# A four-layer graph network on one core: four score tiles, values ahead of places, 16 units beside the search, and row sums on ScalarE

## The diff under test

Scores are kept for four tiles (two more lie in the area of an operand that is idle in the search). For the last four tiles all values are found first, the steps that need only values follow, and then come the four places. The high and low parts of the last operand are made for all eight blocks behind the search and no longer within it. Sixteen units stand beside the search, one in each of tiles 8 to 23, where there were 34, 17 of them behind the scores of the last tile; the other 112 follow the search, the first 18 whole, then every second one split. Of the rows of `adj` eight pieces of 1024 columns (in blocks 2 to 6) are loaded a second time by rows, by GpSimd's queue, and added up by ScalarE with an accumulating copy; VectorE leaves out the 32 units that they cover. The plan may split more units of layer 0 in the time that it reckons free on VectorE. The order of ScalarE's steps in the search stays.

```diff
+PIECE = 1024
+ROW_PIECES = ((), (), (2,), (2, 3), (2, 3), (2, 3), (3,), ())
-LAST_US, NEAR_US, NEAR_FIRST = 1.7, 5.37, 5.0
-UNITS_A_TILE, UNITS_AHEAD = 3.0, 16
-SPLIT_EVERY = 2
+LAST_US, NEAR_US, NEAR_FIRST = 1.7, 5.37, 37
+UNITS_A_TILE, UNITS_AHEAD = 3.0, 0
+BESIDE, WHOLE_FIRST, SPLIT_OF = 16, 18, (1, 0)
...
+        for b in range(NB):
+            parts = [(b, n, c) for n in range(TPB) for c in range(len(ROW_PIECES[b]))]
+            for i, part in enumerate(parts):
+                self.row_sums[b * UNITS + (2 * i + 1) * UNITS // (2 * len(parts))] = part
...
-        for c in range(28):
-            v = self.last_visit(c % 2, ended[c // 2], False)
-            at = 8 + c // 3 * 4 + c % 3
-            self.beside.setdefault(at if at < NT - 2 else NT - 1, []).append(v)
-        for u in ended[:6]:
-            self.beside[NT - 1].append(self.last_visit(2, u, False))
+        for c in range(BESIDE):
+            self.beside.setdefault(8 + c, []).append(self.last_visit(c % 2, ended[c // 2], False))
         self.search_end = len(self.visits)
-        for b in range(2):
-            for u in ended[-HALVES:]:
+        for u in ended[BESIDE // 2:]:
+            for b in range(2):
                 self.last_visit(b, u, False)
         for b in range(2, NB):
             for u in range(UNITS):
-                if b > 2 or u not in ended[:6]:
-                    self.last_visit(b, u, u % SPLIT_EVERY == SPLIT_EVERY // 2)
+                k = len(self.visits) - self.search_end
+                self.last_visit(b, u, k >= WHOLE_FIRST and SPLIT_OF[k % len(SPLIT_OF)])
...
+    def by_columns(self, b, u):
+        return u * UK * P // PIECE not in ROW_PIECES[b]
...
-                self.vector_us = max(self.vector_us, self.us - 4 * VECTOR_US) + VECTOR_US
+                self.vector_us = max(self.vector_us, self.us - 4 * VECTOR_US)
+                self.vector_us += self.by_columns(b, kb * HALVES + half) * VECTOR_US
                 split = split or b > 0 and self.vector_us + VECTOR_US <= self.us + SPLIT_US + BEHIND_US
...
-        scores = [at("scores0", [P, N], fp32, hi_at), at("scores1", [P, N], fp32, even + 16384)]
+        scores = [at("scores0", [P, N], fp32, hi_at), at("scores1", [P, N], fp32, even + 16384),
+                  at("scores2", [P, N], fp32, odd_at), at("scores3", [P, N], fp32, odd_at + 16384)]
...
+            def add_piece(b, n, c):
+                i = pieces.index((b, n, c))
+                act.wait_ge(row_loaded[i % 2], 16 * (i // 2 + 1))
+                f(row_piece[:, i % 2, :], row_piece[:, i % 2, :], ACT.Copy,
+                  accum_out=row_sum[:, b, n, c:c + 1]).then_inc(row_summed, 1)
...
             def pair_out(i):
                 t = seek[i]
-                if i >= 2:
-                    act.wait_ge(scanned, i - 1)
+                if i >= 4:
+                    act.wait_ge(scanned, i - 3)
...
-                act.wait_ge(last_ready, m + 1)
-                f(flat(G_hi[1], b), flat(G_last, b), ACT.Copy).then_inc(lasthi_ready, 1)
...
             act.wait_ge(scanned, NT)
+            act.wait_ge(last_ready, NB)
+            for b in range(NB):
+                f(flat(G_hi[1], b), flat(G_last, b), ACT.Copy).then_inc(lasthi_ready, 1)
...
             for v in PLAN.visits[UNITS:PLAN.rows_end]:
-                if v.feeds[0] == 0:
+                if v.feeds[0] == 0 and PLAN.by_columns(v.b, v.u):
                     add_unit(v)
...
-            for i in range(NT - 2):
+            for i in range(NT - TPB):
                 scan(i)
...
-                elif i >= TPB:
-                    last_rest(i // TPB - 1)
             m = NB - 1
+            scan_values(NT - 4)
+            new_degrees(m - 1)
+            scan_values(NT - 3)
+            new_inverse(m - 1)
             scan_values(NT - 2)
             scan_values(NT - 1)
             clamp(m)
             new_degrees(m)
             new_inverse(m)
-            scan_places(NT - 2)
-            scan_places(NT - 1)
-            last_rest(m - 1)
-            last_rest(m)
+            for i in range(NT - TPB, NT):
+                scan_places(i)
+            for b in range(NB):
+                last_rest(b)
...
+            for i, (b, n, c) in enumerate(pieces):
+                if i < 2:
+                    pool.wait_ge(used, b * UNITS - SLOTS)
+                else:
+                    pool.wait_ge(row_summed, i - 1)
+                pool.dma_start(row_piece[:, i % 2, :], rows_in[b, n, ROW_PIECES[b][c], :, :]).then_inc(row_loaded[i % 2], 16)
```

More of the change, by code:

```diff
@@ L102, in __init__ @@
         self.place(0.0, flush=True)
+        self.sum_count, self.row_sums, n = {}, {}, 0
+        for v in self.visits[:NB * UNITS]:
+            self.sum_count[v.n], n = n, n + self.by_columns(v.b, v.u)
+        self.sum_count[NB * UNITS] = n
+        for b in range(NB):
+            parts = [(b, n, c) for n in range(TPB) for c in range(len(ROW_PIECES[b]))]
+            for i, part in enumerate(parts):
+                self.row_sums[b * UNITS + (2 * i + 1) * UNITS // (2 * len(parts))] = part
         ended = [b * HALVES + half for b in sorted(range(NB), key=lambda b: self.rank[3, b]) for half in range(HALVES)]
         self.beside = {}
-        for c in range(28):
-            v = self.last_visit(c % 2, ended[c // 2], False)
-            at = 8 + c // 3 * 4 + c % 3
-            self.beside.setdefault(at if at < NT - 2 else NT - 1, []).append(v)
-        for u in ended[:6]:
-            self.beside[NT - 1].append(self.last_visit(2, u, False))
+        for c in range(BESIDE):
+            self.beside.setdefault(8 + c, []).append(self.last_visit(c % 2, ended[c // 2], False))
         self.search_end = len(self.visits)
-        for b in range(2):
-            for u in ended[-HALVES:]:
+        for u in ended[BESIDE // 2:]:
+            for b in range(2):
                 self.last_visit(b, u, False)
@@ L119, in __init__ @@
             for u in range(UNITS):
-                if b > 2 or u not in ended[:6]:
-                    self.last_visit(b, u, u % SPLIT_EVERY == SPLIT_EVERY // 2)
+                k = len(self.visits) - self.search_end
+                self.last_visit(b, u, k >= WHOLE_FIRST and SPLIT_OF[k % len(SPLIT_OF)])
+        self.out_at = {self.spans[4, b, 4][1] + 4: b for b in range(NB - 1)}
+        self.turn_at = {self.spans[4, b, 4][1] + 5: b for b in range(NB - 1)}
         opened = sorted(self.spans, key=lambda g: (self.spans[g][0], g[0]))
@@ L130, in __init__ @@
             if t % TPB == TPB - 1:
-                at = min(max(at, self.search_end + 13, self.spans[4, t // TPB, 4][1] + 8), len(self.visits))
+                at = min(max(at, self.spans[4, t // TPB, 4][1] + 8), len(self.visits))
                 self.rows_due.setdefault(at, []).append(t // TPB)
@@ L225, in settle, with gnn_stack @@
         self.eng.wait_ge(self.sem, self.n)
-def gnn_stack(nc, x_in, at_in, pack_in, scaled_rows, out):
+def gnn_stack(nc, x_in, at_in, rows_in, pack_in, scaled_rows, out):
     fp32, bf16, u32, r32 = mybir.dt.float32, mybir.dt.bfloat16, mybir.dt.uint32, mybir.dt.float32r
@@ L281, in gnn_stack @@
         sq_aug = at("sq_aug", [P, NB, BLK], r32, sums_at)
+        row_piece = at("row_piece", [P, 2, PIECE], fp32, sums_at + 8192)
         gate_r, new, gate_z, cand = (colsum[:, i, :] for i in range(4))
@@ L292, in gnn_stack @@
         degree = sb("degree", [P, NB, TPB])
+        row_sum = sb("row_sum", [P, NB, TPB, 2])
         deg_pair = sb("deg_pair", [P, 2, TPB])
@@ L325, in gnn_stack @@
         at_loaded = [sem(f"at_loaded{s}") for s in range(SLOTS)]
-        used, summed = sem("used"), sem("summed")
+        used, summed, row_summed = sem("used"), sem("summed"), sem("row_summed")
+        row_loaded = [sem(f"row_loaded{i}") for i in range(2)]
         upper_ready, lower_ready = sem("upper_ready"), sem("lower_ready")
@@ L362, in gnn_stack @@
         row_end = lambda p, b: PLAN.spans[p, b, p][1] + 1
+        pieces = [(b, n, c) for b in range(NB) for n in range(TPB) for c in range(len(ROW_PIECES[b]))]
         slot_of = lambda v: PLAN.split_count[v.n] % STAGED
@@ L388, in load_unit @@
                     sp.wait_ge(used, v.n - SLOTS + 1)
-                    if v.n - SLOTS < NB * UNITS:
-                        sp.wait_ge(summed, v.n - SLOTS + 1)
+                    before = PLAN.visits[v.n - SLOTS]
+                    if before.n < NB * UNITS and PLAN.by_columns(before.b, before.u):
+                        sp.wait_ge(summed, PLAN.sum_count[before.n] + 1)
                 sp.dma_start(ring[:, s, :, :], at_in[v.b, v.u, :, :, :]).then_inc(at_loaded[s], 16)
@@ L441, in operand_of @@
                 else:
-                    pe.wait_ge(lastlo_ready if v.split else last_ready, nth_in(3, kb))
+                    pe.wait_ge(last_ready, nth_in(3, kb))
+                    if v.split:
+                        pe.wait_ge(lastlo_ready, kb + 1)
             def visit(v):
@@ L662, in _ @@
                 for v in PLAN.beside.get(i, ()):
-                    if v.b == 2:
```

(44 more changed lines are left out.)

## The program it belongs to

```python
h = relu(layernorm(x)); x = x + relu(concat(h, adj @ h) @ W.T + b)                  # layer 0
h = relu(layernorm(x)); x = x + unit_rows(norm(adj + I) @ h @ W.T + b)              # layer 1: rsqrt of row sums
h = relu(layernorm(x)); x = x + gru(relu(adj @ h @ Wm.T + bm), h)                   # layer 2
h = relu(layernorm(x))                                                              # layer 3
d = 1 / sqrt(adj.sum(-1));  z = leaky_relu(d * (adj @ (d * h)) @ W1 + b1)
S = exp(-sqrt(max(sq_i + sq_j - 2 z @ z.T, 0) + 1e-10) / 2), the 4 largest of each row kept
A2 = S + adj;  d2 = 1 / sqrt(A2.sum(-1));  x = x + d2 * (A2 @ (d2 * h)) @ W2 + b2
```

## Where the time went without the edit

| | |
|---|---|
| median of three runs | 1369.27 us |
| profiled execution: its time, its span | 1368.41 us, 1366.5 us |
| busy in the span: PE, DVE, ACT, POOL | 1313.5, 1129.6, 795.4, 134.2 us |
| chain that ended last, by engine | PE 66%, DVE 29%, ACT 2%, issue 2% |
| stretch 60 to 330 us (layer 0): PE, DVE, ACT busy of 270; traffic | 268.21, 240.57, 95.71 us; 217 GB/s |
| stretch 902 to 1156 us (search): PE, DVE, ACT busy of 254 | 241.29, 252.83, 149.75 us |
| stretch 1156 to 1367 us: PE, DVE, ACT, POOL busy of 211 | 199.86, 134.41, 152.76, 125.22 us |
| search, one tile: values (MAX8), places (FIND_INDEX8) | 4.415 us, 4.419 us |
| granted clock | 0.996 |

### Profiler output for the unedited kernel

One profiled execution on the slowest core, in us unless ns is written; L12 is line 12 of the kernel. 1 busy time (PEld: TensorE's weight loads), 2 busy tenths in 40 slices (PEclk: granted clock), 3 DMA queues, 4 the chain that ended last, 5 costly groups with the idle time before them and its releaser, 6 DMA issues.

```text
span 1366.5 us, 15557 instructions
## 1 busy us (share of the span) xinstructions
PE 1313.5 (96%) x5452; PEld 960.5 (70%) x5452; DVE 1129.6 (83%) x1538; ACT 795.4 (58%) x1173; POOL 134.2 (10%) x146
## 2 busy tenths in 40 slices
PE   7999999999899999999999999998999999999997
PEld 4556677778777875778777777876677777656664
DVE  8998889988999797767664898769999999845665
ACT  2322233446666587766555678655666565568885
POOL 0000000000000000000000100000000000077775
PEclk9999999999999999999999999999999999999999
DMA  9777766557876695566555889910111111499996
GB/s 354 232 261 243 233 203 209 190 185 244 298 265 227 192 352 170 192 225 204 190 186 172 306 285 321 350 58 1 39 54 54 54 39 54 156 354 385 383 383 231
DMA packets 82862, 291.49 MB, mean 213 GB/s; under 512 B 10849, under 2 KB 10977, under 8 KB 82785
## 3 DMA queue, kind: packets, MB, share of 16 engines
q1 hardware_dynamic: 78048, 280.01, 59.5%
q0 software_dynamic: 4736, 10.49, 2.3%
HBM read 286.27 MB, written 4.19 MB: 213 GB/s over the span
## 4 chain that ended last, share of the span: by engine, by line
PE 66%; DVE 29%; ACT 2%; issue 2%; DMA 0%; SPq 0%; ACTq 0%; DVEq 0%
PE ps L469 15%; PE ps L464 14%; PE ps L466 14%; PE ps L465 13%; DVE best_at L1187 9%; DVE rows_T L1183 9%; DVE A_lo L1111 5%; PE ps L539 1%; PE ps L567 1%; PE ps L568 1%; PE ps L502 1%; PE ps L508 1%; DVE hn L966 1%; PE ps L526 1%; DVE stats L951 1%
## 5 line engine op out<-in xcount | busy, mean ns | idle before, releaser
L679 ACT ACTIVATE A_hi<-ring 128x1024 fp32r<-128x1024 f32 x378 | 390.3, 1055 | 104.5 <-PE ps L466 91.9
L1111 DVE TENSOR_TENSOR A_lo<-ring,A_hi 128x1024 fp32r<-128x1024 f32 x333 | 395.7, 1218 | 55.3 <-ACT A_hi L679 53.0
L464 PE MATMUL ps<-A_hi,G_odd_hi 128*128 128x512 f32 x602 | 256.2, 426 | 2.1 <-DVE A_lo L1111 2.1
L466 PE MATMUL ps<-A_hi,G_odd_lo 128*128 128x512 f32 x602 | 235.9, 392 | 0.0
L465 PE MATMUL ps<-A_lo,G_odd_hi 128*128 128x512 f32 x602 | 234.8, 390 | 0.0
L679 ACT ACTIVATE scores<-ps,neg_sq 128x1024 f32<-128x1024 f32 x128 | 137.4, 1112 | 51.6 <-PE ps L640 33.8
L464 PE MATMUL ps<-A_hi,G_even_hi 128*128 128x512 f32 x386 | 162.7, 421 | 0.2 <-DVE A_lo L1111 0.2
L469 PE MATMUL ps<-ring,G_last 128*128 128x512 f32 x332 | 152.5, 592 | 0.0
L466 PE MATMUL ps<-A_hi,G_even_lo 128*128 128x512 f32 x386 | 150.7, 391 | 0.0
L465 PE MATMUL ps<-A_lo,G_even_hi 128*128 128x512 f32 x386 | 150.3, 389 | 0.0
L1183 DVE MAX8 rows_T<-scores 128x8 f32<-128x4096 f32 x32 | 141.3, 4415 | 7.3 <-ACT scores L679 7.3
(11 more groups left out here) (136 smaller groups left out, 1516.1 us busy)
## 6 DMA issues: line engine op xcount, KB each, us to landing
ring<-adj_t SPq DMA_DIRECT2D x524, 512.0 KB, 4.8
X<-x_rows SPq DMA_DIRECT2D x8, 256.0 KB, 7.0
scaled_rows<-G_last POOLq DMA_DIRECT2D x8, 256.0 KB, 2.7
landing<-scaled_rows,best_at POOLq DMA_INDIRECT x128, 5.4
out_rows<-X SPq DMA_DIRECT2D x8, 256.0 KB, 5.7
pack<-packed SPq DMA_DIRECT2D x1, 836.0 KB, 14.7
pack<-packed SPq DMA_DIRECT2D x1, 192.0 KB, 3.5
```

Source lines behind the costliest of these rows:

```text
L464: mm(acc, G_hi[odd][:, kb, t, :], hi, start=start, stop=False)
L466: done = mm(acc, G_lo[odd][:, kb, t, :], hi, start=False, stop=stop)
L679: return nc.scalar.activation(out_ap, in_ap, func, **k)
L1111: v_.tensor_tensor(A_lo[:, s, :, :], ring[:, s, :, :], hi, ALU.subtract).then_inc(lower_ready, 1)
```

## Expected

The prediction took TensorE as almost never idle in the first layer and VectorE as the search's limit, about 8.9 us a tile. Terms -8 - 4 - 2 + 1.7 + 3 gave about -9: 1359 us, range 1347 to 1369.

## Measured

Run time stayed within half a per cent, down by 0.35%.

The changed kernel takes 1365.78 us (median; 1361.11 to 1367.55) against 1369.84 for the kernel before in the same comparison: ratio 0.9965, 95% interval 0.9956 to 0.9974. It is faster, by about 4 to 5 us, where 1359 had been forecast. The two profiled spans are 1366.5 and 1363.8 us, 2.7 apart; the granted clock is 0.996 before and 0.990 after.

A forecast was written before the change was run, and what follows sets the result against it.

The forecast's parts named there:

- Row sums on ScalarE: First layer: 32 additions moved from VectorE let 32 units become splits, saving TensorE 10.9 us, counted as 8.
- Operand passes out of the search: Search: six VectorE passes for the last operand, 0.67 us each, leave it, -4 us.
- Four score tiles: Search: should let TensorE run ahead, but ScalarE's order keeps the lead near two tiles; no size of its own.
- Values of the last four tiles first: End of the search: the new order of the last four tiles was given -2 us.
- One unit fewer beside the search: Search: one unit fewer stands beside it, a cost of +1.7 us.
- The first split unit: Behind the search: places of four tiles and eight operand passes come first, so it starts later, about +3 us.

## Looking back

### Why the prediction was right in its direction and wrong in its size

The forecast was 1359 us, from a sum of about -9; measured were 1365.78 us, about -4 to -5. The direction came from the row sums. The end of the search went wrong: the forecast gave the new order of the last four tiles -2 and the later first split unit +3, and both were priced as if TensorE kept its pace behind a wait. The parts:

**Row sums on ScalarE: right, a little too large.** The forecast took all 32 additions that VectorE drops to become split units, 10.9 us, and counted 8. The old plan has 63 whole units in layer 0 and the new one 42: 21 became split, since the blocks served ran out of whole units (blocks 4 to 6 have one each left). 21 x 0.34 = 7.1 us. With the row sums moved to ScalarE and nothing else changed the old kernel gains 6.6 us (1363.49 against 1370.11), ratio 0.9947 (0.9930 to 0.9964). They are the source of the whole gain.

**Operand passes out of the search: right.** 4 us were forecast; from the first search pass to the similarity behind the 28th tile the trace shows 250.5 in place of 254.1 us, 3.6 less.

**Four score tiles: right that they bring no lead.** With the evictions made to wait as with two tiles the kernel took 1366.83 us, 1.1 more than with the four.

**Values of the last four tiles first: the mechanism incomplete, +1.0 in place of -2.** Measured from the similarity behind the 28th tile to the end of the last scores, the change takes 22.5 us in place of 21.5. VectorE needs 4.4 us for the values of a tile, TensorE about 7.4 us for its scores. With the places moved behind, VectorE has nothing to do between values and idles 10.2 us (3.30, 3.89 and 2.98); the last place is found at 1195.9 us as before, although VectorE came to the last block 9.9 us earlier. TensorE, too, waits 3.23 us for an eviction, and then the first matmuls of successive groups of four start 1.7 to 1.9 us apart where 0.93 is usual, the lower of its two clock levels (1.2 and 2.4 GHz). That clock is what turns the term round: in the kernel whose row sums all stay on VectorE a wait of 3.22 us for the same eviction was followed by the upper level, the same 72 matmuls took 16.78 us in place of 19.42, and the stretch took 19.9 us, a gain of 1.7 on the kernel before and close to the -2. Two other orders of ScalarE's steps moved these waits and gained nothing: 1373.66 us with the steps two tiles later throughout, and 1368.74 us with them later from tile 20 on; of the 3 us that this is above the changed kernel 2.9 us lie ahead of the search. Whether another order saves the waits is open.

**One unit fewer beside the search: right, a little too large.** +1.7 was forecast. Behind the last scores stand 112 units where 111 stood, 47 of them split where 45 were, which by 1.72 us a unit and 0.34 less for a split one is 1.0.

**The first split unit: the step that failed.** The forecast put a later first split down as about +3 us, the wait alone. The 18 whole units end at about 1199.8 us; the last place and the eight passes over the operand, all behind the search now, make the first split unit ready only at 1203.43. TensorE idles 3.64 us, close to the forecast, and runs at the lower clock behind it, which the forecast put at nothing: the first whole and split pair takes 1.4 us more than the usual 3.10 (4.87 from 1203.43 to 1208.30, 0.35 of it for transposes). That is 5.1 in place of 3. With 22 whole units first, and nothing else changed, both are gone and the kernel takes 1361.14 us, 4.6 less; as that kernel also does two splits fewer, which costs TensorE 0.7, the wait with its clock was worth about 5.3. The Trainium skill ("TensorE: Matmul & The Clock Gate", Terms) puts the penalty of time at the lower clock at that time multiplied by the share of the clock pulses held back. By that rule the 3.4 us that the trace has at half clock there would cost an estimated 1.7 us, and the measured 1.4 roughly agrees.

**Main cause.** The gain is that of the row sums, 6.6 us. The search part, alone, makes the kernel slower by a ratio of 1.0022 (1.0012 to 1.0032; 1374.03 against 1370.14 us). The two profiled spans differ by 2.7 us where the sum says about 9, so about 6.6 are missing. The lower clock behind TensorE's two waits is 4.0 of them (2.6 behind the wait for an eviction, 1.4 behind the wait for the first split unit), the row sums 1.7 (6.3 in this pair of executions in place of 8), and the longer wait for the first split unit 0.6; the other terms are within 0.7 of the forecast. The first split unit alone is shown by taking its wait away; the 2.6 us come from two traces with the same work at the two clocks, not from a change made for it. Single executions of the changed kernel lie as low as 1361.1 us with a mean granted clock of 0.994, and most near 1365.7 with 0.990. No trace was taken of the low ones; executions in which the clock stays up behind both waits would be about 4.0 us shorter, which fits, but is not shown.

### What to carry to other kernels

When work is put off behind a stage, count on the other engine how long it has work that does not need it: here 18 units of 1.72 us were two or three too few, and that cost more than the moved work had taken. Price a wait of TensorE with what its clock may do behind it: here 1.4 and 2.6 us on top of waits of 3.6 and 3.2. Doing all passes of one kind first only helps if the engine that feeds them keeps up; the passes of the other kind between them, 4.4 us each, were what hid a producer that needs 7.4 us a tile against 4.4. And an addition moved off an engine is worth only as many better forms of work as are left to take its place: 21 of 32.

### What the runs showed of the hardware

Waits of TensorE of 3.2 and 3.6 us were followed in the changed kernel by matmuls at half the pace, and a wait of 10.6 us too in the variant with ScalarE's steps later from tile 20 on. It need not come: the same wait of 3.2 us in the kernel whose row sums all stay on VectorE, and waits of about 1.4 us in the kernel before, were followed by the usual pace. The loss was 2.6 us on 72 matmuls of the scores and 1.4 us on the first pair of units; the granted clock of the stretch from 1200 to 1240 us was 0.96 with the 3.64 us wait, 0.85 with the 10.6 us wait and 1.00 without one. The second load of 16.8 MB beside layer 0 did no harm that shows: traffic there rose from 217 to 288 GB/s, and the gain is the one that the 21 units account for.
